# Experts' logits computed as tokens by experts in a decoder-layer kernel

## The diff under test

The ReLU outputs `hT` become the stationary operand and W2 the moving one, so that `logits` yields tokens by experts at once. `transpose_logits`, ACT's `evac_logits`, the tile `lgT` and their semaphores go. The bias, now laid out as a row of 8 for each of the 128 partitions, is added by DVE as a new first step of the softmax; the maximum is then taken from the sum in `lg`.

```diff
-        b2_s = sb("b2_s", [EXPERTS, 1])
+        b2_s = sb("b2_s", [P, EXPERTS])
-            def evac_logits(j):
-                act.wait_ge(lgT_ready, j + 1)
-                cols = slice(0, len(o_tiles(j)) * P)
-                act.activation(lgT[:, cols], b_vo[1][0:EXPERTS, cols], ACT.Identity, bias=b2_s[:, 0:1]
-                               ).then_inc(lgT_evac, 1)
             def logits_exp(j):
-                act.wait_ge(lg_step, 2 * j + 2)
+                act.wait_ge(lg_step, 3 * j + 3)
...
                 logits = b_vo[1][:, 2 * P:2 * P + nt * EXPERTS].rearrange("p (t e) -> p t e", e=EXPERTS)
-                dve.tensor_reduce(lgm[:, 0:nt], logits, AX_X, ALU.max).then_inc(lg_step, 1)
-                dve.wait_ge(lg_step, 2 * j + 1)
-                dve.tensor_tensor(lg[:, 0:nt, :], logits,
-                                  lgm[:, 0:nt].unsqueeze(2).broadcast_to([P, nt, EXPERTS]),
+                rows = lg[:, 0:nt, :]
+                dve.tensor_tensor(rows, logits, b2_s[:].unsqueeze(1).broadcast_to([P, nt, EXPERTS]),
+                                  ALU.add).then_inc(lg_step, 1)
+                dve.wait_ge(lg_step, 3 * j + 1)
+                dve.tensor_reduce(lgm[:, 0:nt], rows, AX_X, ALU.max).then_inc(lg_step, 1)
+                dve.wait_ge(lg_step, 3 * j + 2)
+                dve.tensor_tensor(rows, rows, lgm[:, 0:nt].unsqueeze(2).broadcast_to([P, nt, EXPERTS]),
                                   ALU.subtract).then_inc(lg_step, 1)
...
             def transpose_x(n):
-                    pe.wait_ge(lg_step, 2 * (n - 5) + 2)
+                    pe.wait_ge(lg_step, 3 * (n - 5) + 1)
...
             def logits(j):
                 pe.wait_ge(h_evac, j + 1)
-                cols = slice(0, len(o_tiles(j)) * P)
-                for k in range(KD):
-                    mm = pe.matmul(b_vo[1][0:EXPERTS, cols], w2_s[:, k, :], hT[:, k, cols], start=(k == 0),
-                                   stop=(k == KD - 1))
-                mm.then_inc(lgT_ready, 1)
-            def transpose_logits(j):
-                pe.wait_ge(lgT_evac, j + 1)
                 for n in range(len(o_tiles(j))):
-                    mm = pe.transpose(b_vo[1][:, 2 * P + n * EXPERTS:2 * P + (n + 1) * EXPERTS],
-                                      lgT[:, n * P:(n + 1) * P], ident[0:EXPERTS, 0:EXPERTS])
+                    for k in range(KD):
+                        mm = pe.matmul(b_vo[1][:, 2 * P + n * EXPERTS:2 * P + (n + 1) * EXPERTS],
+                                       hT[:, k, n * P:(n + 1) * P], w2_s[:, k, :], start=(k == 0), stop=(k == KD - 1))
                 mm.then_inc(lg_ready, 1)
```

More of the change, by code:

```diff
@@ L104, in build @@
         hT = sb("hT", [P, KD, 2 * P])
-        lgT = sb("lgT", [EXPERTS, 2 * P])
         lg = sb("lg", [P, 2, EXPERTS])
@@ L181, in build @@
         out2_ready, out2_added = sem("out2_ready"), sem("out2_added")
-        lgT_ready, lgT_evac = sem("lgT_ready"), sem("lgT_evac")
         h_ready, h_evac, lg_ready, lg_step, lg_exp, alpha_done = (
@@ L634, in _ @@
             normalize(5)
-            evac_logits(0)
             evac_pT2(7)
@@ L645, in _ @@
             normalize(7)
-            evac_logits(1)
             logits_exp(1)
@@ L651, in _ @@
             relu(2)
-            evac_logits(2)
             logits_exp(2)
@@ L657, in _ @@
             evac_avT(4)
-            evac_logits(3)
             evac_avT(5)
@@ L1367, in _ @@
             transposes2(7)
-            transpose_logits(0)
             pv2(6)
@@ L1385, in _ @@
             ranks(3)
-            transpose_logits(1)
             experts(1)
@@ L1394, in _ @@
             experts(2)
-            transpose_logits(2)
             ranks(5)
@@ L1402, in _ @@
             transpose_av(5)
-            transpose_logits(3)
             ranks(6)
@@ L1436, in lay_out @@
         "b1": a["L0_ffn_b1"].reshape(KD, P).T,
-        "b2": a["L0_ffn_b2"].reshape(EXPERTS, 1),
+        "b2": np.tile(a["L0_ffn_b2"].reshape(1, EXPERTS), (P, 1)),
     }
```

## The program it belongs to

```python
h = relu(x @ W1 + b1)                         # tokens x 256
alpha = softmax(h @ W2 + b2, axis=-1)         # tokens x 8, the "logits" are h @ W2 + b2
vx = einsum('krd,bsd->bskr', V, x)            # 8 experts of rank 64
uvx = einsum('kdr,bskr->bskd', U, vx)
out = einsum('bsk,bskd->bsd', alpha, uvx)
x = layernorm(x + out)
```

## Where the time went without the edit

| | before |
|---|---|
| time, median of 3 | 301.63 us |
| profiled execution: time / span | 301.9 / 300.1 us |
| granted TensorE clock, mean | 0.995 |
| PE busy | 281.1 us (94%) |
| PE weight loads busy | 243.7 us (81%) |
| DVE busy | 156.7 us (52%) |
| ACT busy | 152.5 us (51%) |
| GpSimd (POOL) busy | 94.0 us (31%) |
| chain that ended last | PE 72%, DVE 10%, issue 6%, POOL 4%, ACT 4% |
| of it, `logits` (line 1306) | 1% |

### Its profile

The page is one execution under the profiler, slowest core; times in us unless marked ns, Lnnn a source line. Parts: engine busy times, 40 slices in busy tenths (PEclk is TensorE's granted clock), DMA queues, the critical chain, the costliest instruction groups (busy, mean ns, idle before and its releaser), DMA issues.

```text
span 300.1 us, 8116 instructions
## 1 busy us (share of the span) xinstructions
PE 281.1 (94%) x3337; PEld 243.7 (81%) x3337; DVE 156.7 (52%) x322; ACT 152.5 (51%) x313; POOL 94.0 (31%) x118
## 2 busy tenths in 40 slices
PE   8999999999999999999999999999976688999992
PEld 4778898889999989999988999989754467688782
DVE  3767776502155530245550115557789998557555
ACT  4483667530477652167754047754646547633351
POOL 7114435500156310016630014642134454120011
PEclk9999999999999999999999999999999999999997
DMA  7964000520000440000161000020000000000021
GB/s 232 272 225 132 9 3 3 212 96 7 0 2 2 140 156 18 2 2 2 44 239 23 11 0 2 2 72 2 1 2 0 2 3 2 2 0 2 0 70 52
DMA packets 9199, 15.39 MB, mean 51 GB/s; under 512 B 3472, under 2 KB 6032, under 8 KB 9168
## 3 DMA queue, kind: packets, MB, share of 16 engines
q1 hardware_dynamic: 9024, 14.79, 15.5%
q10 hardware_dynamic: 144, 0.13, 0.1%
HBM read 13.08 MB, written 0.92 MB: 47 GB/s over the span
## 4 chain that ended last, share of the span: by engine, by line
PE 72%; DVE 10%; issue 6%; POOL 4%; ACT 4%; SPq 2%; DMA 1%; POOLq 0%; DVEq 0%; ACTq 0%
PE b_vo L971 26%; PE b_qk L971 21%; PE b_z L1050 4%; PE b_st L1033 4%; PE b_z L971 3%; PE b_st L971 3%; POOL w_l L349 2%; PE b_st L1017 2%; DVE mx L886 2%; DVE raw L893 2%; SPq L291 2%; PE b_st L1102 1%; DVE rs L875 1%; PE b_st L1251 1%; PE b_vo L1306 1%
## 5 line engine op out<-in xcount | busy, mean ns | idle before, releaser
L349 POOL TENSOR_TENSOR w_l<-raw,w_h 128x256 fp32r<-128x256 f32 (+1 forms) x50 | 45.7, 929 | 69.6 <-ACT w_h L433 61.9
L971 PE MATMUL b_qk<-xt_h,w_h 128*128 128x448 f32 x128 | 47.8, 373 | 0.9 <-DVE xt_l L805 0.9
L971 PE MATMUL b_qk<-xt_l,w_h 128*128 128x448 f32 x128 | 46.6, 364 | 0.0
L971 PE MATMUL b_qk<-xt_h,w_l 128*128 128x448 f32 x128 | 46.6, 364 | 0.0
L447 ACT COPY qT<-b_qk 128x448 f32<-128x448 f32 x32 | 17.1, 533 | 41.3 <-PE b_qk L971 39.6
L704 DVE TENSOR_TENSOR prob<-b_st,mask 120x448 f32<-120x448 f32 x16 | 10.0, 624 | 48.6 <-PE b_st L1033 48.6
L342 POOL TENSOR_TENSOR probn<-prob,rinv 120x448 f32<-120x448 f32 x16 | 15.1, 944 | 58.5 <-DVE rinv L715 58.5
L728 DVE TENSOR_TENSOR acc<-b_vo,acc 128x512 f32<-128x512 f32 (+1 forms) x16 | 10.0, 624 | 43.6 <-PE b_vo L971 43.4
L971 PE MATMUL b_vo<-w_h,z_h 128*128 128x256 f32 x112 | 31.7, 283 | 0.5 <-POOL w_l L349 0.5
L971 PE MATMUL b_vo<-w_l,z_h 128*128 128x256 f32 x112 | 31.4, 280 | 0.0
L971 PE MATMUL b_vo<-w_h,z_l 128*128 128x256 f32 x112 | 31.3, 280 | 0.0
(11 more groups left out here) (163 smaller groups left out, 627.1 us busy)
## 6 DMA issues: line engine op xcount, KB each, us to landing
raw<-weights SPq DMA_DIRECT2D x18, 512.0 KB, 4.7
acc<-x SPq DMA_DIRECT2D x1, 896.0 KB, 5.4
v<-v SPq DMA_DIRECT2D x56, 16.0 KB
raw<-weights SPq DMA_DIRECT2D x2, 384.0 KB, 7.2
out<-acc SPq DMA_DIRECT2D x3, 256.0 KB, 2.2
ctx_raw<-ctxT SPq DMA_DIRECT2D x2, 238.0 KB, 8.1
xraw<-xT SPq DMA_DIRECT2D x2, 224.0 KB, 3.3
xraw<-xT SPq DMA_DIRECT2D x1, 448.0 KB, 4.6
```

The source lines that it names most:

```text
L349: pool.tensor_tensor(cols(w_l), cols(raw), cols(w_h).bitcast(F32), ALU.subtract).then_inc(w_lo[m], 1)
L971: last = pe.matmul(out_, a, b, start=(start and n == 0), stop=(stop and n == len(steps) - 1), **kw)
```

## A guess before measuring

TensorE was taken to hold most of the last 50 us. Savings of 1.65 us (three pairs) and 0.25 us (last tile), less 0.2 us for the addition, gave 1.7, taken as 1.5: 300.1 us, range 299.4 to 301.1.

## Timing with the edit

The kernel now needs 0.51% less time.

The changed kernel takes 300.99 us (median of 20 runs) where the kernel before takes 302.37 us (median of 20 runs beside it). The ratio is 0.9949, with a 95% interval of 0.9935 to 0.9963. By this ratio, which is used from here on, the kernel takes 1.54 us less, between 1.1 and 2.0 us; the two medians differ by 1.38 us.

The account below looks back on a forecast made before the run.

Parts of the forecast that it names:

- A pair's gain: Logits of a pair of tiles on TensorE, last 50 us: 0.55 us saved per pair, 1.65 us for three pairs.
- The new logits: TensorE, per pair: eight matmul instructions with 8 moving columns take about 0.63 us, including the switch to the next work.
- What is removed: TensorE, per pair: 1.18 us go, 0.96 us of logits and 0.22 us of their transposes back.
- The last tile: Logits of the last tile on TensorE: from 0.60 to about 0.35 us, saving 0.25 us.
- The bias addition in the last softmax: VectorE's new addition, between an evacuation and the maximum: costs about 0.2 us in the last group's chain only.
- ACT's evacuation beside the chain: ScalarE's evacuation of the logits, last 50 us: lies beside the chain; no saving counted for its removal.
- The first pair's gain: First pair of tiles: a little may be lost waiting for normalized tokens, so 1.5 us taken instead of 1.7 us.
- The way to the other side: New logits' float32 weight loads: passes cost 0.15 us each, a pair gains nothing, end at 301.9 us; no separate chance.

## Review

### Why the prediction was right

The forecast was 1.5 us less, and the measured difference is 1.54 us. The main cause is as it was told: in the last 50 us TensorE is the engine that the end waits for in most places, and the change takes work from it. With only the small transposes put back on TensorE, read by nobody, the stage from the first hidden product to the end grew by 0.99 us; with only W2 made stationary again, and no transposes, it grew by 0.83 us; with the bias addition left out it shrank by 0.21 us. 0.99 + 0.83 - 0.21 = 1.61 us of the 1.72 us by which the stage is shorter after the change. That these effects simply add is an assumption that no run tested, and the remaining 0.11 us stay open. The wait of the old transposes for ACT's evacuation does not explain them: it shows as 0.16 and 0.17 us without a weight load ahead of the transposes of the first pair and of the last tile, and the same 0.16 and 0.17 us are there with the transposes put back and no evacuation to wait for.

That the number fits so closely is in part luck. Several terms were off and made up for each other, as the points show, and the measured time is known only to between 1.1 and 2.0 us.

Point by point:

- A pair's gain, 0.55 us as 1.18 us removed less 0.63 us added. Measured: 0.48, 0.65 and 0.69 us, 1.82 us for the three where 1.65 us were forecast. Between large products 1.46 us were removed (0.96 us of logits, 0.09 us ahead of them, 0.41 us for the transposes) and 0.81 us added: both terms were sized too small, by 0.28 and 0.18 us, and the difference held.
- The new logits, 0.63 us, taken from small transposes at 0.07 us for a further one. Measured: 0.81 us, 0.10 us a pass. That the transposes' stationary has as many columns did not make it a good measure: in their place the two passes of a plain product of 8 rows took 0.31 us, where two transposes of 8 rows took 0.22 us. The kind of operation has to match, not only the shape.
- What is removed, 1.18 us, read as the busy time in the chain. Measured: about 0.1 us more at each end of the small transposes between large products (0.41 us for 0.22 us in place), and 0.09 us ahead of the old logits. The Trainium skill says in "TensorEngine Tiling (Array Packing)", Key Properties, that changing the tiling mode, and not just the tile, drains TensorE. The traces agree as far as they go, though none shows that a small stationary is another mode, nor a drain as such: with an 8-row stationary between 128-row products the weight load started 0.33 us after the last product's start, with its own product; with 128 rows it started under the running one. The loss behind is there with 128 rows as well (0.08 us), so it does not belong to the small stationary.
- The last tile, 0.25 us. Measured: 0.08 us, from W2 stationary put back alone. There the logits wait for ACT's ReLU, so nothing was to be had from the gap ahead, and four passes hold TensorE for 0.47 us instead of 0.54 us. These 0.17 us too much made up for the 0.17 us too little on the three pairs.
- The bias addition in the last softmax, 0.2 us, and nothing in the others. Measured: 0.20 us in the last group, 0.01 us before it.
- ACT's evacuation beside the chain, worth nothing. Measured: put back alone, the stage is 43.17 us long, as without it.
- The first pair's gain might be lost in part in the waits for normalized tokens; for this 0.2 us were taken off the sum of 1.7 us. It was not: the stage is 1.72 us shorter. The first pair gained only 0.48 us because its transposes stood between other small products, where they cost 0.19 us and not 0.4 us. After the change the chain there runs through ACT's exponential and DVE's scaling, for which TensorE waits 0.20 us, but before it waited 0.24 us for the tokens, and hidden(1) starts 2.00 us after its tokens' transposes in both kernels. So the 1.5 us are nearer to the measured total than the 1.7 us for no reason that a run bears out.

The way to the other side, 0.15 us a pass, would have needed half again what a pass costs; at 0.10 us it did not come about. (With the added step its end would be 301.63 + 0.2 = 301.8 us and not 301.9 us.)

### What to carry to other kernels

A tiny transpose or a product with a tiny stationary between full-size ones can cost TensorE more than its rows in the trace, here 0.41 us for 0.22 us: read the start of the next full-size product against its usual spacing, and look whether the weight load began under the product before. If a small result is wanted turned round, try the large operand as the stationary one and let the small one move: eight short passes (0.81 us) were cheaper here than four long ones with a turn after them (0.96 and 0.22 us, and 0.28 us around them). The work that left an engine with slack (ACT) brought nothing by leaving it, and the step added to another (DVE) cost 0.20 us only where its chain had no slack, at the very end.

### What the runs showed of the hardware

- Fewer rows can cost more. A plain float32 product with 128 columns stationary and 8 moving added 0.22 and 0.23 us between full-size products with 128 rows, and 0.53 and 0.49 us with 8 rows. The load itself is nearly the same (187 to 192 ns and 181 to 185 ns), while a transpose loads the same 8 rows in 133 to 137 ns. The Trainium skill says in "TensorE: Matmul & The Clock Gate", LDWEIGHTS, that the columns set the time of a load and the rows do not; the loads' durations agree, the time lost around them does not follow from it.
- A float32 product of 128 columns stationary and 8 moving runs as two passes, 0.10 us each in the logits (eight in 0.81 us). With the operands exchanged, 8 columns stationary and 256 moving, a pass takes 0.24 us (four in 0.96 us), so 32 times as many moving columns cost 2.4 times as much.
- A float32 piece between fp32r products also costs behind it: the first product after it takes 0.08 to 0.11 us longer to the next start (read for the second and third pair), behind small transposes, behind the logits in either operand order and behind a plain product of 128 rows alike.
